# Key-value sums on two 64-column tiles of the array, with the work around the last sum put in another order

## The chip, the cores and the metric

The kernel runs on all eight cores of one Trainium2 chip. Each core computes one element of the batch, and the cores exchange nothing. A core has TensorE (PE: matmuls, with a weight load, PEld, ahead of each), VectorE (DVE), ScalarE (ACT), GpSimd (POOL) and a queue that issues DMAs (SP). The engines run side by side, each in its own program order, and wait for one another by semaphores. The metric is the device time of the slowest core in microseconds (us).

## What is computed

An input of 8 x 1024 x 128 goes through a linear-attention encoder of four layers and then through a gated network with ternary weights. Cut to what this case needs (`DK` is 8, there are 16 heads, `L` is 4 layers):

```python
def _linear_attention(q, k, v):
    qp = jax.nn.elu(q) + 1.0
    kp = jax.nn.elu(k) + 1.0
    kv = jnp.einsum('bshd,bshm->bhmd', kp, v)
    ksum = jnp.sum(kp, axis=1)
    z = 1.0 / (jnp.einsum('blhd,bhd->blh', qp, ksum) + EPS_ATTN)
    return jnp.einsum('blhd,bhmd,blh->blhm', qp, kv, z)

def _encoder_layer(x, ...):
    h = _layernorm(x, ln1_s, ln1_b)
    q, k, v = h @ Wq + bq, h @ Wk + bk, h @ Wv + bv      # each as 16 heads of 8
    x = x + (_linear_attention(q, k, v) @ Wo + bo)
    h = _layernorm(x, ln2_s, ln2_b)
    return x + (jax.nn.relu(h @ W1 + b1) @ W2 + b2)
```

`kv` is needed only where the head of the key equals the head of the value: 16 blocks of 8 x 8 on the diagonal of a 128 x 128 product.

## The kernel before

The residual `xc` lies with its 128 features on the partitions and 1024 tokens along the row. Tokens are worked on in four segments (`s`, 256 tokens, two chunks of 128 each) or two tiles (`t`, 512 tokens). Most products are made exact enough by splitting each operand into a high and a low part (`hhi`, `hlo`, `whi`, `wlo`, type fp32r); the key-value sums, the folds, the sums of squares and the denominators are plain fp32 matmuls, each of which the profile records as two MATMULs.

The layers are called 0 to 3 here. A layer's attention half runs as follows, and the order on every engine is the order in which the code is written:

- ScalarE turns the variance of each segment into its reciprocal root (`act_ln_var`, L468, then `act_rstd`, L473); VectorE multiplies (`hhi`, L320; `hf`, L330; for the last segment on the bank, L327, and its `hlo`, L337, on VectorE too; the other `hlo` on GpSimd).
- TensorE makes keys and values of a segment (`pe_kv_hi`, L615 and L616, `pe_kv_lo`, L624) and the queries of a tile (`pe_q_hi`, L640 and L641, `pe_q_lo`, L647).
- ScalarE takes the exponential of the keys (`act_key`, L479), copies the values (`act_value`, L485) and takes the exponential of the queries (`act_q`, L491). VectorE finishes keys (`dve_kp`, L347) and queries (`dve_qp`, L353).
- `pe_kvsum` (L657) adds up, over the eight chunks of tokens, `kp` (128 columns, the stationary operand) against `v` with two columns of ones behind it (130 columns moving), into bank 2. Only with the last chunk do the sums count: `kvsum_mm`.
- `dve_kv_masks` (L361, L362) takes the column of key sums into `kbc` and the diagonal blocks into `kvm`. `pe_den` (L666) makes a segment's denominator from `kbc` and `qp`; ScalarE inverts it (`act_ln_den`, L498, `act_rz`, L504); VectorE scales the queries (`dve_qz`, L377).
- `kvm` is transposed (`pe_kvt`, L673), copied (`dve_kvt`, L367), multiplied with Wo (`pe_m`, L679) and copied again (`dve_kvo`, L372); `pe_out` (L685) and `dve_add_attn` (L382) end the half.

Work that is not the attention's is laid between: `pe_fold(l + 1, 0)` (L589, two matmuls of 192 columns that fold the next layer's norm into its weights; `dve_fold_add`, L297, takes the result), and the preparation of the gated network's weights in eleven slots of 512 columns: `act_f_hi` (L517) and `pool_f_lo` (L553) split a slot, `dve_low_max` (L401) reduces its low part.

Of the kernel before, what the change touches and what calls it, by code (L numbers as in the profile page):

```python
# [8 lines left out]
F32 = mybir.dt.float32  # L9
# [15 lines left out]
SC = SEG // P  # L25
KB = HID // P
WARM_UP, KEEP_WARM = 11, 8
DK = D // H
# [41 lines left out]
def encoder_ffn(nc, x, consts, embed, wpack, vecs, brow, fpack, out):  # L70
    with ExitStack() as ctx:
        def sb(name, shape, dt=F32, to=ctx):
            return to.enter_context(nc.sbuf_tensor(name, shape, dt))
# [32 lines left out]
        rsum = sb("rsum", [P, 1 + KB], F32, lay)  # L106
        qp, kp, v = sb("qp", [P, T], F32, lay), sb("kp", [P, CH, D], F32, lay), sb("v", [P, CH, D + 2], F32, lay)
        emb, qz = sb("emb", [P, T], F32, lay), sb("qz", [P, T], F32, lay)
# [104 lines left out]
        def values(s):  # L213
            return bank(KEYVALUE[s]).rearrange("p (c d) -> p c d", d=2 * D)[:, :, D:2 * D]

# [139 lines left out]
        def dve_kv_masks(l):  # L355

            dve = nc.vector
            dve.wait_ge(kvsum_mm, l + 1)
            if l == 0:
                dve.wait_ge(cst_in, 16)  # L360
            dve.tensor_tensor(kbc[:, :], mask, bank(KVSUM)[:, D:D + 1].broadcast_to([P, P]), ALU.mult).then_inc(kbc_done, 1)  # L361
            dve.tensor_tensor(kvm[:, :], bank(KVSUM)[:, 0:D], mask, ALU.mult).then_inc(kvm_done, 1)  # L362

# [117 lines left out]
        def act_value(l, s):  # L481
            act = nc.scalar
            act.wait_ge(kv_mm, SEGS * l + s + 1)
            after(act, kvsum_mm, l)
            act.activation(v[:, s * SC:(s + 1) * SC, 0:D], values(s), ACT.Copy).then_inc(v_done, 1)  # L485

# [162 lines left out]
        def pe_kvsum(l, s):  # L649

            pe = nc.tensor
            if l == 0 and s == 0:
                pe.wait_ge(v_set, 1)
            pe.wait_ge(kp_done, SEGS * l + s + 1)
            pe.wait_ge(v_done, SEGS * l + s + 1)
            for c in seg_chunks(s):
                last = pe.matmul(bank(KVSUM)[:, 0:D + 2], kp[:, c, :], v[:, c, :], start=c == 0, stop=c == CH - 1)  # L657
            if s == SEGS - 1:
                last.then_inc(kvsum_mm, 1)
# [391 lines left out]
        with nc.Block() as block:  # L1051
# [48 lines left out]
            def _(pool):  # L1100
                pool.memset(ones[:, :], 1.0).then_inc(ones_set, 1)
                pool_eye()
                pool.memset(v[:, :, D:D + 2], 1.0).then_inc(v_set, 1)
                pool.memset(half_neg[:, :], -0.5)
# [5 lines left out]
                for l in range(L):  # L1110
                    new = f_slots(l - 1) if l > 0 else ()
                    lo(pool, 2 * l, 0)
                    lo(pool, 2 * l, 1)
                    lo(pool, 2 * l, 2)
                    pool_centre(l)
                    if l == 0:
                        pool_w1_lo(0)
                    pool_w2_lo(l)
                    pool_f_lo(new[2:])
                    pool_square(2 * l + 1, 2)  # L1120
                    pool_square(2 * l + 1, 3)
                    lo(pool, 2 * l + 1, 0)
                    lo(pool, 2 * l + 1, 1)
                    lo(pool, 2 * l + 1, 2)
                    lo(pool, 2 * l + 1, 3)
                    if l < L - 1:
                        pool_qkv_lo(l + 1)
                        pool_w1_lo(l + 1)
                        pool_f_lo(f_slots(l)[:2])
# [10 lines left out]
            def _(act):  # L1140
# [9 lines left out]
                for l in range(L):  # L1150
# [10 lines left out]
                    act_rstd(2 * l, 2)  # L1161
                    act_ln_var(2 * l, 3)
                    act_key(l, 0)
                    act_rstd(2 * l, 3)
                    act_value(l, 0)
# [13 lines left out]
                    if l > 0:  # L1179
                        act_f_hi(f_slots(l - 1)[2:])  # L1180
                    act_ln_den(l, 0)
# [14 lines left out]
                    act_ln_var(n, 2)  # L1196
                    act_rstd(n, 2)
                    act_ln_var(n, 3)
                    act_rstd(n, 3)
# [57 lines left out]
            def _(dve):  # L1257
# [19 lines left out]
                for l in range(L):  # L1277
# [34 lines left out]
                    dve_kp(l, 2)  # L1312
                    dve_kp(l, 3)
                    dve_qp(l, 1)
                    dve_kv_masks(l)
                    if l < L - 1:
                        dve_fold_add(l + 1, 0)
                    dve_kvt(l)
                    dve_low_max(new[:1])
                    dve_qz(l, 0)  # L1320
                    dve_kvo(l)
                    dve_qz(l, 1)
# [3 lines left out]
                    dve_qz(l, 3)  # L1326
                    dve_add_attn(l, 2)
                    dve_add_attn(l, 3)
                    for s in range(SEGS):
# [65 lines left out]
            def _(pe):  # L1395
# [13 lines left out]
                for l in range(L):  # L1409
# [17 lines left out]
                    pe_kv_lo(l, 2)  # L1427
                    pe_kv_hi(l, 3)
                    pe_q_hi(l, 1)
                    pe_kv_lo(l, 3)  # L1430
                    pe_q_lo(l, 1)
                    if l == 0:
                        pe_constants()
                    for s in range(SEGS):
                        pe_kvsum(l, s)
                    if l < L - 1:
                        pe_fold(l + 1, 0)
                    pe_den(l, 0)
# [93 lines left out]
```

## Time and profile before

| | us |
|---|---|
| median of 3 runs | 189.57 (189.45 to 190.18) |
| the profiled execution | 189.74 |
| its span on the slowest core (core 1) | 188.0 |
| PE busy | 174.1 (93%) |
| DVE busy | 144.2 (77%) |
| ACT busy | 127.4 (68%) |
| POOL busy | 71.8 (38%) |

The profiled execution's own time is 1.74 us more than its span from the first instruction to the last. In the timeline a line can stand for several instructions in a row; its first number is the start of the first in us, its second the time from that start to the end of the last. The end of a matmul holds the pipeline's latency, so in a row of matmuls the next one starts before the last ends. What stands in brackets is the time the engine was idle before, and what ended it. In the chain of waits the first number is where a piece starts on the chain and the second how long it holds the chain.

### The profile page before, as it was taken

Reading aid. Unit: us, or ns where it says so; the run is one execution under the profiler, and the core shown is the slowest. Engines: PE = TensorE matmul, PEld = TensorE weight load, DVE = VectorE, ACT = ScalarE, POOL = GpSimd, SP = SyncE. Lnnn points to the kernel's source line nnn. Section 1 sums busy time; section 2 is a strip of 40 time slices with the busy share of each in tenths; the row PEclk is TensorE's granted clock in tenths of the full one; section 3 lists DMA queues with packets and bytes.
Section 4 is the critical chain, followed back from the end, with each engine's and each line's share of the span. In section 5 each row is a group of like instructions: output and inputs, shape, how many; then the busy total and the mean of one; then the engine's idle time right before and its main releaser. Section 6 shows DMA issues by size and latency. Waiting matters only on the chain.

```text
span 188.0 us, 3092 instructions; the slowest of 8 cores (186.1 to 188.0 us)
## 1 busy us (share of the span) xinstructions
PE 174.1 (93%) x964; PEld 144.7 (77%) x964; DVE 144.2 (77%) x370; ACT 127.4 (68%) x314; POOL 71.8 (38%) x96
## 2 busy tenths in 40 slices
PE   7989999999999899999999999998789889999970
PEld 7978878878978779978898859896566658888850
DVE  6875887997887998887989788969679384554354
ACT  2557677867877847877877777457362389998461
POOL 2453437385556385556387526000352020000020
PEclk9999999999999999999999999999699999999999
DMA  4999531000050000000000000000000000000011
GB/s 109 255 318 326 203 105 64 4 0 2 0 165 6 2 0 0 2 3 0 0 0 3 2 0 0 3 0 5 0 0 0 0 2 0 3 0 0 0 54 58
DMA packets 2904, 7.97 MB, mean 42 GB/s; under 512 B 452, under 2 KB 1220, under 8 KB 2760
## 3 DMA queue, kind: packets, MB, share of 16 engines
q1 hardware_dynamic: 2744, 7.75, 13.5%
q8 instruction: 8, 0.13, 0.3%
q14 instruction: 8, 0.07, 0.1%
q10 hardware_dynamic: 144, 0.02, 0.1%
HBM read 7.25 MB, written 0.52 MB: 41 GB/s over the span
## 4 chain that ended last, share of the span: by engine, by line
PE 68%; DVE 20%; ACT 7%; issue 2%; POOL 1%; DVEq 0%; ACTq 0%; POOLq 0%
PE bank L878 9%; PE bank L601 8%; PE bank L881 8%; DVE alo L388 5%; PE bank L657 4%; PE bank L685 4%; PE bank L589 4%; PE bank L559 4%; PE bank L666 3%; PE bank L707 3%; PE bank L708 2%; PE bank L632 2%; PE bank L630 2%; PE bank L631 2%; DVE xt L837 2%
## 5 line engine op out<-in xcount | busy, mean ns | idle before, releaser
L337 POOL TENSOR_TENSOR hlo<-hf,hhi 127x256 fp32r<-127x256 f32 x28 | 20.6, 740 | 15.3 <-DVE hf L330 14.4
L537 POOL TENSOR_TENSOR wlo<-wall,whi 128x512 fp32r<-128x512 f32 (+1 forms) x12 | 14.3, 1195 | 17.9 <-ACT whi L434 17.9
L320 DVE TENSOR_TENSOR hhi<-xc,bank 127x256 fp32r<-127x256 f32 x32 | 13.4, 419 | 8.6 <-ACT bank L473 8.2
L468 ACT ACTIVATE bank<-bank 128x256 f32<-128x256 f32 x32 | 11.7, 366 | 12.1 <-PE bank L601 11.8
L601 PE MATMUL bank<-sq,ones 128*128 128x256 f32 x64 | 19.0, 399 | 1.0 <-ACT sq L449 0.8
L388 DVE SCALAR_TENSOR_TENSOR alo<-bank,ahi 128x512 fp32r<-128x512 f32 x32 | 19.5, 677 | 0.0
L510 ACT ACTIVATE ahi<-bank 128x512 fp32r<-128x512 f32 x32 | 16.5, 604 | 3.6 <-PE bank L716 3.6
L878 PE MATMUL bank<-ahi,fhi 128*128 128x512 f32 x40 | 16.1, 404 | 2.4 <-POOL alo L929 0.8
L449 ACT ACTIVATE sq<-xc 128x256 f32<-128x256 f32 x27 | 10.9, 415 | 10.2 <-DVE xc L394 6.3
L707 PE MATMUL bank<-hhi,whi 128*128 128x256 f32 x64 | 17.1, 304 | 0.1
L630 PE MATMUL bank<-ahi,whi 128*128 128x256 f32 (+1 forms) x48 | 16.5, 343 | 0.5 <-DVE alo L388 0.5
L881 PE MATMUL bank<-alo,fhi 128*128 128x512 f32 x40 | 15.6, 391 | 0.0
L708 PE MATMUL bank<-hhi,wlo 128*128 128x256 f32 x64 | 15.6, 279 | 0.0
L631 PE MATMUL bank<-ahi,wlo 128*128 128x256 f32 (+1 forms) x48 | 15.3, 318 | 0.0
L632 PE MATMUL bank<-alo,whi 128*128 128x256 f32 (+1 forms) x48 | 15.3, 318 | 0.0
L553 POOL TENSOR_TENSOR flo<-fw,fhi 128x512 fp32r<-128x512 f32 x11 | 13.9, 1281 | 0.0
L967 ACT ACTIVATE g<-bank,vec 128x512 f32<-128x512 f32 x16 | 11.5, 717 | 3.4 <-PE bank L881 3.4
L601 PEld LDWEIGHTS bank<-sq,ones 128*128 128x128 f32 x64 | 10.2, 188 | 4.5 <-ACT sq L449 3.0
L707 PEld LDWEIGHTS bank<-hhi,whi 128*128 128x128 f32 x64 | 12.0, 188 | 1.5 <-DVE hf L330 0.8
L878 PE MATMUL bank<-ghi,fhi 128*128 128x512 f32 x32 | 12.6, 395 | 0.0
L881 PE MATMUL bank<-glo,fhi 128*128 128x512 f32 x32 | 12.6, 392 | 0.0
L473 ACT ACTIVATE bank<-bank 128x256 f32<-128x256 f32 x32 | 12.0, 374 | 0.7
(159 smaller groups left out, 490.7 us busy)
## 6 DMA issues: line engine op xcount, KB each, us to landing
fw<-fpack SPq DMA_DIRECT2D x1, 2816.0 KB, 17.2
wall<-wpack SPq DMA_DIRECT2D x3, 448.0 KB, 3.6
wall<-wpack SPq DMA_DIRECT2D x4, 320.0 KB, 5.8
xt<-x SPq DMA_DIRECT2D x2, 256.0 KB, 4.6
emb<-embed SPq DMA_DIRECT2D x2, 256.0 KB, 5.4
out<-ob SPq DMA_DIRECT2D x4, 128.0 KB, 2.1
wall<-wpack SPq DMA_DIRECT2D x1, 256.0 KB, 6.8
wall<-wpack SPq DMA_DIRECT2D x1, 192.0 KB, 4.8
```

The source lines that it names most:

```text
L337: engine.tensor_tensor(feats(hlo)[:, seg(s)], product, feats(hhi)[:, seg(s)], ALU.subtract).then_inc(lo_done[s], 1)
L388: dve.scalar_tensor_tensor(alo[:, m, tile(t)], bank(4 * t + m), 0.0, ahi[:, m, tile(t)], ALU.max, ALU.subtract).then_inc(rlo_done, 1)
L510: act.activation(ahi[:, m, tile(t)], bank(4 * t + m), ACT.Relu).then_inc(rhi_done, 1)
L537: pool.tensor_tensor(wlo[:, l % 2, cols], wall[:, l % 2, cols], whi[:, l % 2, cols], ALU.subtract).then_inc(done, 1)
L601: pe.matmul(rstd(j, s), ones[:, :], sq[:, seg(s)], start=True, stop=True).then_inc(var_done, 1)
L630: pe.matmul(out_ap, lhi, rhi, start=start, stop=False)
L631: pe.matmul(out_ap, llo, rhi, start=False, stop=False)
L632: return pe.matmul(out_ap, lhi, rlo, start=False, stop=stop)
L707: pe.matmul(o, whi[:, l % 2, w1_cols(m)], hhi[:, seg(s)], start=s % SPT == 0, stop=False)
L708: pe.matmul(o, wlo[:, l % 2, w1_cols(m)], hhi[:, seg(s)], start=False, stop=False)
L878: pe.matmul(out_ap, fhi[:, w], xh, start=start, stop=False)
L881: return pe.matmul(out_ap, fhi[:, w], xl, start=False, stop=stop)
```

## The change

The layout of `v` becomes two halves of 64 features with two columns of ones behind each. A key-value sum of a chunk becomes two matmuls: the first 64 key features (stationary, 64 columns) against the first 64 value features and the ones (66 columns moving), into partitions 0 to 63 of the bank, and the same for the second halves, into partitions 64 to 127. So 16 instructions of 64 x 66 stand for 8 of 128 x 130. The masks read the two halves by a broadcast. The orders around it change with it:

- TensorE: keys and values of the fourth segment in full before the second tile's queries; the first half of the fold ahead of the last segment's sums, the second behind them (not in layer 3, which has no fold).
- VectorE: the masks ahead of the second tile's `qp`; `kvt` ahead of the fold's addition; `kvo` ahead of the first `qz`; one `lomax` reduction from ahead of `qz` to between the last two additions.
- ScalarE: the last segment's `rstd` ahead of the first keys; the fourth slot's `fhi` from behind `whi` of W2 to behind the third `rstd` of the second norm.
- GpSimd: the fourth slot's `flo` to behind the next layer's `wlo` of query, key and value weights.

```diff
+HALF = D // 2
+VC = HALF + 2
...
-        qp, kp, v = sb("qp", [P, T], F32, lay), sb("kp", [P, CH, D], F32, lay), sb("v", [P, CH, D + 2], F32, lay)
+        qp, kp, v = sb("qp", [P, T], F32, lay), sb("kp", [P, CH, D], F32, lay), sb("v", [P, CH, 2, VC], F32, lay)
...
-            return bank(KEYVALUE[s]).rearrange("p (c d) -> p c d", d=2 * D)[:, :, D:2 * D]
+            return bank(KEYVALUE[s]).rearrange("p (c two h d) -> p c two h d", two=2, h=2, d=HALF)[:, :, 1]
+
+        def half(h):
+
+            return slice(h * HALF, (h + 1) * HALF)
...
-            dve.tensor_tensor(kbc[:, :], mask, bank(KVSUM)[:, D:D + 1].broadcast_to([P, P]), ALU.mult).then_inc(kbc_done, 1)
-            dve.tensor_tensor(kvm[:, :], bank(KVSUM)[:, 0:D], mask, ALU.mult).then_inc(kvm_done, 1)
+            dve.tensor_tensor(kbc[:, :], mask, bank(KVSUM)[:, HALF:HALF + 1].broadcast_to([P, P]), ALU.mult).then_inc(kbc_done, 1)
+            sums = bank(KVSUM)[:, 0:HALF].rearrange("p (o d) -> p o d", o=1).broadcast_to([P, 2, HALF])
+            dve.tensor_tensor(kvm[:, :].rearrange("p (h d) -> p h d", h=2), sums, mask.rearrange("p (h d) -> p h d", h=2),
+                              ALU.mult).then_inc(kvm_done, 1)
...
-            act.activation(v[:, s * SC:(s + 1) * SC, 0:D], values(s), ACT.Copy).then_inc(v_done, 1)
+            act.activation(v[:, s * SC:(s + 1) * SC, :, 0:HALF], values(s), ACT.Copy).then_inc(v_done, 1)
...
             for c in seg_chunks(s):
-                last = pe.matmul(bank(KVSUM)[:, 0:D + 2], kp[:, c, :], v[:, c, :], start=c == 0, stop=c == CH - 1)
+                for h in range(2):
+                    last = pe.matmul(bank(KVSUM)[half(h), 0:VC], kp[:, c, half(h)], v[:, c, h, :], start=c == 0, stop=c == CH - 1)
...
-                    pool_f_lo(new[2:])
+                    pool_f_lo(new[2:3])
...
                         pool_qkv_lo(l + 1)
+                        pool_f_lo(new[3:])
                         pool_w1_lo(l + 1)
...
+                    act_rstd(2 * l, 3)
                     act_key(l, 0)
-                    act_rstd(2 * l, 3)
...
-                        act_f_hi(f_slots(l - 1)[2:])
+                        act_f_hi(f_slots(l - 1)[2:3])
...
                     act_rstd(n, 2)
+                    if l > 0:
+                        act_f_hi(f_slots(l - 1)[3:])
                     act_ln_var(n, 3)
...
                     dve_kp(l, 3)
+                    dve_kv_masks(l)
                     dve_qp(l, 1)
-                    dve_kv_masks(l)
+                    dve_kvt(l)
                     if l < L - 1:
                         dve_fold_add(l + 1, 0)
-                    dve_kvt(l)
-                    dve_low_max(new[:1])
+                    dve_kvo(l)
                     dve_qz(l, 0)
-                    dve_kvo(l)
...
                     dve_add_attn(l, 2)
+                    dve_low_max(new[:1])
                     dve_add_attn(l, 3)
...
                     pe_kv_hi(l, 3)
+                    pe_kv_lo(l, 3)
                     pe_q_hi(l, 1)
-                    pe_kv_lo(l, 3)
                     pe_q_lo(l, 1)
...
-                    for s in range(SEGS):
+                    for s in range(SEGS - 1):
                         pe_kvsum(l, s)
                     if l < L - 1:
-                        pe_fold(l + 1, 0)
+                        pe_fold(l + 1, 0, range(1))
+                    pe_kvsum(l, SEGS - 1)
+                    if l < L - 1:
+                        pe_fold(l + 1, 0, range(1, 2))
```

TensorE in layer 2, from the fourth segment's keys to the first transpose, before (`bank<-hlo,whi` and `bank<-hhi,...` at 512 columns are the queries, `bank<-v,kp` the sums, `bank<-wall,fold` the fold, `bank<-qp,kbc` the first denominator):

```order
L615 MATMUL bank<-whi,hhi 128x256
L616 MATMUL bank<-wlo,hhi 128x256
L640 MATMUL bank<-hhi,whi 128x512
L641 MATMUL bank<-hhi,wlo 128x512
L624 MATMUL bank<-whi,hlo 128x256 x2
L647 MATMUL bank<-hlo,whi 128x512
L657 MATMUL bank<-v,kp 128x130 x8
L589 MATMUL bank<-wall,fold 128x192 x2
L666 MATMUL bank<-qp,kbc 128x256
L673 MATMUL bank<-eye,kvm 128x128
```

and after, in the same place (the line numbers are those of the changed kernel):

```order
L623 MATMUL bank<-whi,hhi 128x256
L624 MATMUL bank<-wlo,hhi 128x256
L632 MATMUL bank<-whi,hlo 128x256 x2
L648 MATMUL bank<-hhi,whi 128x512
L649 MATMUL bank<-hhi,wlo 128x512
L655 MATMUL bank<-hlo,whi 128x512
L666 MATMUL bank<-v,kp 64x66 x12
L597 MATMUL bank<-wall,fold 128x192
L666 MATMUL bank<-v,kp 64x66 x4
L597 MATMUL bank<-wall,fold 128x192
L675 MATMUL bank<-qp,kbc 128x256
L682 MATMUL bank<-eye,kvm 128x128
```

The low part of the keys moved ahead of three query matmuls, and one half of the fold moved in between the third and the fourth segment's sums, so that TensorE goes over from 128 to 64 stationary columns twice and back twice.

VectorE in layer 1, from the finished keys to the last addition, before:

```order
L347 SCALAR_TENSOR_TENSOR kp<-kp,bank 128x256 x2
L353 SCALAR_TENSOR_TENSOR qp<-qp,bank 128x512
L361 TENSOR_TENSOR kbc<-cst,bank 128x128
L362 TENSOR_TENSOR kvm<-bank,cst 128x128
L297 TENSOR_TENSOR wall<-bank,br 128x384
L367 COPY kvt<-bank 128x128
L401 TENSOR_REDUCE lomax<-flo 128x1
L377 TENSOR_TENSOR qz<-qp,bank 128x256
L372 COPY kvo<-bank 128x128
L377 TENSOR_TENSOR qz<-qp,bank 128x256 x2
L382 SCALAR_TENSOR_TENSOR xc<-bank,cent,xc 128x256 x2
```

and after:

```order
L353 SCALAR_TENSOR_TENSOR kp<-kp,bank 128x256 x2
L367 TENSOR_TENSOR kbc<-cst,bank 128x128
L369 TENSOR_TENSOR kvm<-bank,cst 128x128
L359 SCALAR_TENSOR_TENSOR qp<-qp,bank 128x512
L375 COPY kvt<-bank 128x128
L303 TENSOR_TENSOR wall<-bank,br 128x384
L380 COPY kvo<-bank 128x128
L385 TENSOR_TENSOR qz<-qp,bank 128x256 x3
L390 SCALAR_TENSOR_TENSOR xc<-bank,cent,xc 128x256 x2
L385 TENSOR_TENSOR qz<-qp,bank 128x256
L390 SCALAR_TENSOR_TENSOR xc<-bank,cent,xc 128x256
L409 TENSOR_REDUCE lomax<-flo 128x1
```

The masks went ahead of `qp`, `kvt` ahead of the fold's addition, `kvo` ahead of all `qz`, and the reduction behind the third addition.

## Rows read from the trace of the kernel before

**Rows 1.** The page: span, busy time of the engines, chain by engine.

```profile
span 188.0 us, 3092 instructions; the slowest of 8 cores (186.1 to 188.0 us)
PE 174.1 (93%) x964; PEld 144.7 (77%) x964; DVE 144.2 (77%) x370; ACT 127.4 (68%) x314; POOL 71.8 (38%) x96
PE 68%; DVE 20%; ACT 7%; issue 2%; POOL 1%; DVEq 0%; ACTq 0%; POOLq 0%
```

**Rows 2.** The chain of waits in layer 2: start, us, engine and line.

```profile
77.01 1.92 PE bank L657 x16
78.93 0.65 PE bank L589 x4
79.58 0.43 PE bank L666 x2
```

**Rows 3.** The timeline of layer 2, from the last rstd to the masks.

```profile
74.41 0.40 ACT L473 ACTIVATE bank<-bank 128x256 f32<-128x256 f32 x1
...
74.83 0.42 DVE L320 TENSOR_TENSOR hhi<-xc,bank 127x256 fp32r<-127x256 f32 x1 [0.20 <-ACT bank L473]
...
76.24 0.45 ACT L485 ACTIVATE v<-bank 128x256 f32<-128x256 f32 x1
...
76.85 2.08 PE L657 MATMUL bank<-v,kp 128*128 128x130 f32 x16
...
77.30 0.74 DVE L347 SCALAR_TENSOR_TENSOR kp<-kp,bank 128x256 f32<-128x256 f32 x2
...
78.00 0.69 DVE L353 SCALAR_TENSOR_TENSOR qp<-qp,bank 128x512 f32<-128x512 f32 x1
...
78.96 0.29 DVE L361 TENSOR_TENSOR kbc<-cst,bank 128x128 f32<-128x128 f32 x1 [0.27 <-PE bank L657]
```

**Rows 4.** The timeline of layer 2, from the first denominator to the scaled queries.

```profile
79.41 0.59 PE L666 MATMUL bank<-qp,kbc 128*128 128x256 f32 x2
...
80.05 0.37 ACT L498 ACTIVATE bank<-bank 128x256 f32<-128x256 f32 x1 [0.53 <-PE bank L666]
...
81.28 0.28 DVE L372 COPY kvo<-bank 128x128 f32<-128x128 f32 x1
...
82.35 0.42 DVE L377 TENSOR_TENSOR qz<-qp,bank 128x256 f32<-128x256 f32 x1 [0.23 <-ACT bank L504]
```

**Rows 5.** The timeline of layer 3, around the sums.

```profile
103.82 2.07 PE L657 MATMUL bank<-v,kp 128*128 128x130 f32 x16
...
104.26 0.74 DVE L347 SCALAR_TENSOR_TENSOR kp<-kp,bank 128x256 f32<-128x256 f32 x2
...
105.93 0.29 DVE L361 TENSOR_TENSOR kbc<-cst,bank 128x128 f32<-128x128 f32 x1 [0.27 <-PE bank L657]
...
106.27 0.70 PE L666 MATMUL bank<-qp,kbc 128*128 128x256 f32 x2 [0.38 <-DVE kbc L361]
```

**Rows 6.** The timeline elsewhere: a first matmul, weight loads before two-column matmuls.

```profile
58.76 0.47 PE L707 MATMUL bank<-hhi,whi 128*128 128x256 f32 x1
...
59.07 0.28 PE L708 MATMUL bank<-hhi,wlo 128*128 128x256 f32 x1
...
123.66 0.53 PEld L772 LDWEIGHTS bank<-ones,sq 128*128 128x128 f32 x4
```

**Rows 7.** The timeline of layer 1: gaps that moved work goes into.

```profile
56.41 0.48 DVE L382 SCALAR_TENSOR_TENSOR xc<-bank,cent,xc 128x256 f32<-128x256 f32 x1 [0.52 <-PE bank L685]
...
59.15 0.37 ACT L468 ACTIVATE bank<-bank 128x256 f32<-128x256 f32 x1 [0.85 <-PE bank L601]
...
62.89 0.68 DVE L401 TENSOR_REDUCE lomax<-flo 128x1 f32<-128x512 f32 x1
...
65.62 1.17 ACT L517 ACTIVATE fhi<-fw 128x512 fp32r<-128x512 f32 x2
...
65.84 1.30 POOL L537 TENSOR_TENSOR wlo<-wall,whi 128x512 fp32r<-128x512 f32 x1 [3.27 <-ACT whi L434]
```

More of the change, by code:

```diff
@@ L1102, in _ @@
                 pool_eye()
-                pool.memset(v[:, :, D:D + 2], 1.0).then_inc(v_set, 1)
+                pool.memset(v[:, :, :, HALF:VC], 1.0).then_inc(v_set, 1)
                 pool.memset(half_neg[:, :], -0.5)
```

## The prediction

> **What bounds the kernel now.** First the page: TensorE is busy for 174.1 of 188.0 us and holds 68% of the chain that ended last, VectorE 20% [rows 1]. A share says nothing of one stage, so next comes the chain of waits inside the attention half of layer 2. There the reader sees TensorE alone, link after link: 1.92 us in the key-value sums, 0.65 in the fold, then the denominators [rows 2]. Third, the timeline of that stage: the sums stand there as 16 records from 76.85, 2.08 us to the end of the last [rows 3]. In layers 0 to 2 the fold hides the wait for `kbc`; in layer 3, which has no fold, TensorE stands idle for 0.38 us before the first denominator [rows 5]. So what this stage is worth is read from one instant, the start of `kbc`: 78.96 in layer 2, 105.93 in layer 3. All that follows hangs on it.
>
> **One record now.** A record lasts about 0.275 us and the next starts (2.08 - 0.275) / 15 = 0.120 us after it [rows 3]; so 0.155 us of each is pipeline. By the first denominator, 0.59 us for two records of 256 columns of which the last lasts 0.38, a column costs about 0.00083 us [rows 4]; the chain gives the same pitch, 0.43 for two [rows 2]. Then 130 columns are 0.108, and 0.012 comes on top. For 66 columns I get 0.055 + 0.01 = 0.065 us a record. Weight loads of 128 columns before matmuls of only two come every (0.53 - 0.19) / 3 = 0.113 us, 0.19 being one load [rows 6], so they are about as dense as the matmuls are now; that a load of 64 columns takes half is my assumption.
>
> **The sums on two tiles.** 16 records become 32. Whether the two halves run side by side no row shows, so I bound it: 16 x 0.065 = 1.04 us for all sums if they do, 32 x 0.065 = 2.08 if they take turns, 32 x 0.113 = 3.62 if a load costs the same at 64 columns. I take side by side: the halves use other columns of the array, other partitions of the bank and other weights, and loads already run beside matmuls (144.7 us of loads within the same span as 174.1 of matmuls [rows 1]).
>
> **Going over between widths.** No row shows TensorE changing its column width. Below it costs nothing. Above, the pipeline empties (0.155) and the first matmul waits for its own load: after a gap it lasts 0.47 instead of 0.28 us, 0.19 more [rows 6], so 0.35 together. I take 0.1, half of that 0.19, since the nearest row is that of a first matmul and the load is of half width. Three such changes stand ahead of `kbc` in layers 0 to 2 (in, out to the fold, in again), one in layer 3. The Trainium skill bears on this, "TensorEngine Tiling (Array Packing)", section "Key Properties": a change of tiling mode, not merely of tile, drains the engine. What that would be by the rows is the 0.35; it is the third rival.
>
> **The keys arrive earlier.** On ScalarE the last `rstd` (0.40 us) goes ahead of the first keys' exponential; `hhi` of the last segment waits for it (idle 0.20) [rows 3] and starts 0.19 earlier, which is all the reduction in front of it allows. VectorE then runs without a gap to the finished keys, so segment 2's keys are ready at 77.48 and segment 3's at 77.85 instead of 77.67 and 78.04 (two of them in 0.74 from 77.30) [rows 3]. TensorE gets the low part of the last keys about when it wants it; I book +0.06 for the start of the sums, 76.91.
>
> **Layer 2, step by step.** Width change: 77.01. Segments 0 and 1, 8 pairs: 77.53. Segment 2 must wait for its keys, 77.48 and 0.06 for the semaphore: 77.54 to 77.80. Change, 77.90. Half of the fold, two of four records of 0.65 [rows 2]: 78.23. Change, 78.33. Segment 3, 4 pairs: 78.59. Pipeline and semaphore 0.19: `kbc` at 78.78 instead of 78.96, **-0.18**. Second term: the first denominator started 0.45 after `kbc` because the other half of the fold was in front of it (79.41 - 78.96); in layer 3, without it, 0.34 (106.27 - 105.93) [rows 3 to 5]. Now half the fold, 0.33, ends inside that 0.34: **-0.11**. It reaches the end because ScalarE works its eight logarithms and exponentials in one run from the first denominator on (80.05), and VectorE waits 0.23 for that run before the third `qz` [rows 4]. Together -0.29; layers 0 and 1 have the same shape: 3 x -0.29 = -0.87.
>
> **Layer 3.** One change: 103.82 + 0.06 + 0.1 = 103.98; segments 0 and 1 to 104.50; segment 2 waits for keys at 104.26 + 0.37 - 0.17 + 0.06 = 104.52, to 104.78; segment 3 for keys at 105.00 - 0.17 + 0.06 = 104.89, to 105.15; `kbc` at 105.34 instead of 105.93 [rows 5]: **-0.59**. The way out is hidden by the wait for `kbc`.
>
> **What is booked at nothing.** `qp` of the second tile (0.69) behind the masks: it ends about 1.1 us after `kbc` starts, and the third denominator, behind two others and the transpose, wants it at 1.3; were TensorE faster there, this would be next. `kvo` ahead of the first `qz`: the first output is about 0.2 us later against `kbc`, but the additions wait for ScalarE's run as before. One `lomax` reduction (0.68) goes into a gap of 0.52 ahead of the last addition [rows 7]: up to 0.16 a layer in 1 to 3, covered by 0.1 to 0.2 us of fold in front of W1 in layers 1 and 2, so +0.05 at most, in layer 3. One `fhi` (half of 1.17) goes into ScalarE's gap of 0.85, one `flo` (about 1.28) into GpSimd's of 3.27 [rows 7]; if those gaps shrank, the last norm and W1's low weights would be late by the rest. No DMA is issued elsewhere than before. The masks and the copy of `v` handle as many elements as before.
>
> **Sum.** -0.87 - 0.59 = -1.46. The profiled execution has 189.74, the median is 189.57, 0.17 lower: 189.57 - 1.46 = **188.1 us**. With no cost for a width change and 0.055 a record it is 187.2; with 0.2 a change, 188.9. The skill's "TensorE: Matmul & The Clock Gate", "Part 3: Packing small matmuls", measured 2.38 times for three column tiles; an estimate by that ratio for two tiles (1.6) makes a pair 0.08 us, and the sum about 189.0.
>
> **Rivals.**
>
> 1. *The halves take turns* (the side that is slower). Place: the sums; price: 0.065 a record, 32 in a row. Layer 2: 77.01, 78.05, 78.57, fold to 79.00, 79.10 to 79.62, `kbc` 79.81, +0.85 - 0.11 = +0.74; layer 3, 103.98 + 2.08 + 0.19 = 106.25, +0.32. In all +2.5, **192.1**; without a cost for changes +1.5, 191.1. It decides against the change once a pair costs more than about 0.09 us. For it: each half needs its own load, and today's pitch (0.120) lies hardly above that of loads alone (0.113). Against it: the two tiles share no column.
> 2. *The load does not halve*: 3.62 us of sums, `kbc` 2.1 later in layer 2 and 1.75 in layer 3, 3 x 2.0 + 1.75: **197.3**. For it only that no row has a load narrower than 128 columns.
> 3. *Side by side, but each change empties the array* (the skill's rule above): 0.35 each. Layer 2: 77.26, 77.78, 78.04, fold 78.39 to 78.72, 79.07 to 79.33, `kbc` 79.52, +0.56 - 0.11; layer 3: -0.47. 3 x 0.45 - 0.47 = +0.9, **190.5**. For it: the fold was put between, which doubles the changes. Against it: in a row of alternating shapes nothing of the kind shows today.
> 4. *Nothing is gained on the path*: the masks are early, but ScalarE's run or the keys end last anyway. Then **189.6**. Against it: in layers 0 to 2 every link there is TensorE.
>
> **How the numbers follow.** Forecast 0.56 (187.2 to 188.9, most of it below 188.6), rival 1 0.20, rival 2 0.05, rival 3 0.14 (189.0 to 190.6), rival 4 0.05. Forecast, rivals 3 and 4 and the lower part of rival 1 make 8 in 10: 187.1 to 191.6; the forecast's own range is 187.2 to 188.9. A measurement of this kernel can tell about 0.5% from no change, that is below 188.6 or above 190.5. Faster: 0.53. Within: 0.19. Slower: 0.28, from rivals 1 and 2 and the top of 3.
>
> **What would show it.** Right: 128 records of 64 x 66 whose starts come in pairs, some 0.03 us apart on average; 12 instructions in about 0.8 us; `kbc` of layer 3 idle before for less time and 0.6 us earlier against the start of the sums; the denominator 0.34 after `kbc` in every layer. Rival 1: starts 0.06 apart, the sums near 2 us. Rival 2: 0.11 apart. Rival 3: a hole of 0.2 us or more at each of the changes. A `lomax` that ends after the output matmul it stands before, or an idle third denominator waiting for `qp`, would show a cost that I booked at nothing. The forecast is wrong if 66 columns cost much more than half of 130.

## The result, and the profile after

The changed kernel is slightly slower: 191.41 us median of 22 runs against 190.10 of 22 runs of the kernel before beside it. Six of its runs and two of the others fell into a slower state of the chip; without them it is 191.02 against 190.10, and the ratio is 1.0048, with a 95% interval of 1.0029 to 1.0068. The forecast was 188.1, faster by 0.8%. The sign was wrong, and the time lies outside the forecast's own range (187.2 to 188.9); it lies within the wider one that was opened for the rivals (187.1 to 191.6). The profiled execution took 191.43 us.

The page of the changed kernel, on its slowest core, against [rows 1]:

```profile
span 189.7 us, 3224 instructions; the slowest of 8 cores (186.8 to 189.7 us)
PE 172.1 (91%) x1028; PEld 141.1 (74%) x1028; DVE 144.6 (76%) x370; ACT 127.2 (67%) x314; POOL 72.0 (38%) x96
PE 61%; DVE 22%; ACT 9%; issue 3%; DMA 3%; POOL 0%; DVEq 0%; ACTq 0%
```

TensorE does less (172.1 us instead of 174.1) with 64 matmul records more, yet the span is 1.7 us longer, and TensorE's share of the chain fell from 68 to 61%. Some 3 of these 7 points say nothing of the change: here the chain begins with a DMA (3%), and so it does on core 0 of the kernel before, though not on its slowest. The rest went to VectorE (20 to 22%) and ScalarE (7 to 9%), so something other than matmuls got in front.

The slowest core's span is a poor ruler for a change of this size. Before, the first `hhi` starts between 11.74 and 13.24 us, by core, which is when the first data are there; after, between 11.73 and 12.93. And some cores have a granted clock of 0.5 (1.2 GHz) for 3.4 us where the gated network begins, four of eight before and five after. The stretch from the first `hhi` to the reduction of the flag (`flag<-bank`, behind the fourth layer) has neither: on the eight cores it is 111.43 to 111.55 us before and 112.57 to 112.89 after. I use it as the ruler, cut at the starts of a few VectorE instructions and summed over the four layers. Each column is the core with the shortest stretch; the last two columns are experiments told below.

| from the start of ... to the start of ... | before | after | before_with_tiles | tiles_fold_parted |
|---|---|---|---|---|
| first `hhi`, last `hhi` of the first norm | 16.21 | 15.52 | 16.30 | 15.55 |
| ..., first `kp` | 5.43 | 5.41 | 5.43 | 5.41 |
| ..., `kbc` | 12.67 | 12.97 | 11.24 | 11.38 |
| ..., first addition to `xc` | 14.91 | 15.00 | 15.43 | 14.89 |
| ..., last addition | 8.60 | 8.89 | 8.60 | 8.60 |
| ..., last `hhi` of the second norm | 14.09 | 14.34 | 14.05 | 14.09 |
| ..., first `alo` | 10.39 | 11.40 | 10.41 | 10.39 |
| ..., next layer's first `hhi`, or the flag | 29.14 | 29.07 | 29.11 | 29.13 |
| sum | 111.4 | 112.6 | 110.6 | 109.4 |

One line holds almost the whole loss, +1.01 us between the last `hhi` and the first `alo`, and it comes from layer 1 alone (3.53 before, 4.54 after). The rest nearly cancels: -0.69, +0.30, +0.09, +0.29, +0.25.

**The line that costs 1 us.** VectorE in layer 1, changed kernel:

```profile
62.76 0.99 DVE L288 TENSOR_SCALAR fold<-diff,vec 128x127 f32<-128x127 f32 x1
63.68 0.14 DVE L289 COPY fold<-vec 128x1 f32<-128x1 f32 x1
63.74 1.34 DVE L295 TENSOR_SCALAR br<-br,eye 128x256 f32<-128x256 f32 x1
65.00 0.67 DVE L409 TENSOR_REDUCE lomax<-flo 128x1 f32<-128x512 f32 x1
65.60 0.67 DVE L396 SCALAR_TENSOR_TENSOR alo<-bank,ahi 128x512 fp32r<-128x512 f32 x1
```

and GpSimd in the same stretch:

```profile
62.66 1.02 POOL L545 TENSOR_TENSOR wlo<-wall,whi 128x384 fp32r<-128x384 f32 x1
63.63 1.30 POOL L561 TENSOR_TENSOR flo<-fw,fhi 128x512 fp32r<-128x512 f32 x1
66.94 1.31 POOL L545 TENSOR_TENSOR wlo<-wall,whi 128x512 fp32r<-128x512 f32 x1 [2.01 <-ACT whi L442]
```

The addition to `br` (128 x 256, 0.34 us before) is held until the moved `flo` ends (63.63 + 1.30 = 64.93) and ends at 65.08. Above it the same thing stands once more, and stood there before the change too. The kernel before, layer 1, VectorE and GpSimd:

```profile
61.22 0.45 DVE L282 TENSOR_SCALAR fold<-diff,vec 128x127 f32<-128x127 f32 x1
61.66 0.99 DVE L282 TENSOR_SCALAR fold<-diff,vec 128x127 f32<-128x127 f32 x1
62.63 0.34 DVE L289 TENSOR_SCALAR br<-br,eye 128x256 f32<-128x256 f32 x1
...
60.85 0.74 POOL L337 TENSOR_TENSOR hlo<-hf,hhi 127x256 fp32r<-127x256 f32 x1 [0.88 <-DVE hf L330]
61.55 1.01 POOL L537 TENSOR_TENSOR wlo<-wall,whi 128x384 fp32r<-128x384 f32 x1
```

Two equal instructions take 0.45 and 0.99 us. The second ends at 62.65, 0.09 behind `wlo` (62.56). The first ends at 61.67, 0.08 behind GpSimd's `hlo` (61.59), so its 0.45 is hardly its undisturbed length either. VectorE's `lomax` and `alo` behind them run as always. `alo` is what TensorE waits for in the second half of the layer.

**The sums.** TensorE in layer 2, changed kernel, for [rows 3]:

```profile
78.06 0.50 PE L632 MATMUL bank<-whi,hlo 128*128 128x256 f32 x2
...
78.87 0.39 PE L655 MATMUL bank<-hlo,whi 128*128 128x512 f32 x1
...
79.18 0.75 DVE L353 SCALAR_TENSOR_TENSOR kp<-kp,bank 128x256 f32<-128x256 f32 x2
79.19 0.92 PE L666 MATMUL bank<-v,kp 128*64 128x66 f32 x24
...
80.04 0.59 PE L597 MATMUL bank<-wall,fold 128*128 128x192 f32 x2
...
80.56 0.45 PE L666 MATMUL bank<-v,kp 128*64 128x66 f32 x8
80.95 0.59 PE L597 MATMUL bank<-wall,fold 128*128 128x192 f32 x2
81.06 0.29 DVE L367 TENSOR_TENSOR kbc<-cst,bank 128x128 f32<-128x128 f32 x1 [1.14 <-PE bank L666]
...
81.41 0.70 PE L675 MATMUL bank<-qp,kbc 128*128 128x256 f32 x2
```

With a record of 0.222 us, 24 of them in 0.92 start (0.92 - 0.222) / 23 = 0.030 us apart. That is about a quarter of a record's distance before, which is 0.11: the 0.120 of the prediction holds a wait for keys, and in run 3 below 12 records of 128 x 130 take 1.50, (1.50 - 0.275) / 11 = 0.111. In single records the starts come in pairs, 0.007 apart, the next pair 0.058 later. At the prediction's price of a column two records of 66 in turn would need 0.11, so the two halves run side by side. And yet `kbc` starts 81.06 - 79.19 = 1.87 us after the sums begin, where it was 2.11 before. The chain of waits shows what is between, against [rows 2]:

```profile
79.26 0.85 PE bank L666 x24
80.11 0.52 PE bank L597 x2
80.63 0.38 PE bank L666 x8
81.02 0.52 PE bank L597 x2
81.54 0.57 PE bank L675 x2
```

The fold, 0.65 us for four records before, now takes 0.52 for two.

### The profile page after: what moved, and what is told of

It reads as the page before. It is cut to its first block, busy times and chain, and to the rows that moved or that the text cites. A ratio compares the mean times of both kernels' runs of the same rounds, so it can differ in the third digit from the quotient of the medians.

```text
span 189.7 us, 3224 instructions; the slowest of 8 cores (186.8 to 189.7 us)
## 1 busy us (share of the span) xinstructions
PE 172.1 (91%) x1028; PEld 141.1 (74%) x1028; DVE 144.6 (76%) x370; ACT 127.2 (67%) x314; POOL 72.0 (38%) x96
## 4 chain that ended last, share of the span: by engine, by line
PE 61%; DVE 22%; ACT 9%; issue 3%; DMA 3%; POOL 0%; DVEq 0%; ACTq 0%
PE bank L887 9%; PE bank L609 8%; PE bank L890 8%; DVE alo L396 5%; PE bank L597 3%; PE bank L694 3%; DMA vec<-vecs 3%; PE bank L716 3%; PE bank L675 3%; PE bank L717 2%; PE bank L666 2%; PE bank L640 2%; PE bank L638 2%; PE bank L639 2%; DVE xt L846 2%
```

## The experiments

All ratios are to the kernel before, run on the same chip beside each. "The stretch" is the shortest over the cores from the first `hhi` to the flag.

**1. slot_behind_w1.** The changed kernel with:

```diff
                         pool_qkv_lo(l + 1)
-                        pool_f_lo(new[3:])
                         pool_w1_lo(l + 1)
+                        pool_f_lo(new[3:])
```

> The changed kernel with one line moved: on GpSimd the fourth slot's flo goes behind the next layer's w1 low part instead of ahead of it, so that it no longer runs while VectorE adds to br (the TENSOR_SCALAR br<-br,eye, 1.33 us in the changed kernel's layer 1, 0.34 before). Theory A (the two engines shut each other out there): that instruction takes 0.34 again, the first alo of layer 1 starts 1.0 us earlier against the last hhi, and the kernel is 1.0 us faster than the changed one, 0.9995 of the kernel before. Rival B (the loss comes from the two column tiles and their width changes): no change against the changed kernel, 1.005 of the kernel before.

Measured: ratio 1.0028 (1.0010 to 1.0045), stretch 111.8. VectorE's two instructions in layer 1:

```profile
62.04 0.99 DVE L288 TENSOR_SCALAR fold<-diff,vec 128x127 f32<-128x127 f32 x1
...
63.01 0.34 DVE L295 TENSOR_SCALAR br<-br,eye 128x256 f32<-128x256 f32 x1
```

The addition to `br` is back at 0.34, and last `hhi` to first `alo` in layer 1 at 3.53. The second `fold` still takes 0.99 beside `wlo`, as in the kernel before. So theory A holds for this line: 1.0 us. Of it 0.8 stays in the stretch, since in layer 3 first `hhi` to last `hhi` got 0.23 us longer (3.67 to 3.90). The trace has the reason, GpSimd again (the first `hhi` of layer 3 starts at 98.50):

```profile
98.59 1.29 POOL L561 TENSOR_TENSOR flo<-fw,fhi 128x512 fp32r<-128x512 f32 x1
99.82 1.44 POOL L343 TENSOR_TENSOR hlo<-hf,hhi 127x256 fp32r<-127x256 f32 x2
...
102.40 0.42 DVE L326 TENSOR_TENSOR hhi<-xc,bank 127x256 fp32r<-127x256 f32 x1 [0.24 <-ACT bank L481]
```

A `flo` now runs on into layer 3, and the first `hlo` behind it starts 1.32 us after the first `hhi`, where it was 0.90 in the changed kernel. TensorE's sums of squares stand behind the matmul that reads this `hlo`, and so the last `rstd` and the last `hhi` come 0.23 later. The ratio moved by 0.0020 instead of the 0.0053 expected, and 0.9995 lies outside its interval; 0.2 us of what is missing is this new wait; the rest is no more than the two intervals, from separate sets of runs, leave open. The instruction and the stretch are the firmer reading.

**2. before_with_slot.** The kernel before with:

```diff
-                    pool_f_lo(new[2:])
+                    pool_f_lo(new[2:3])
...
                         pool_qkv_lo(l + 1)
+                        pool_f_lo(new[3:])
                         pool_w1_lo(l + 1)
...
-                        act_f_hi(f_slots(l - 1)[2:])
+                        act_f_hi(f_slots(l - 1)[2:3])
...
                     act_rstd(n, 2)
+                    if l > 0:
+                        act_f_hi(f_slots(l - 1)[3:])
                     act_ln_var(n, 3)
```

> The kernel before with only the fourth slot's fhi and flo moved to their new places. Theory A: VectorE's addition to br in layer 1 takes about 1.3 us instead of 0.34, the first alo comes 1.0 us later, the kernel is 1.0 us slower, ratio 1.005. Rival B: nothing changes, 1.000.

Measured: ratio 1.0097 (1.0070 to 1.0124), stretch 112.4, 0.9 longer than before. VectorE:

```profile
64.63 1.34 DVE L289 TENSOR_SCALAR br<-br,eye 128x256 f32<-128x256 f32 x1
```

GpSimd:

```profile
64.52 1.29 POOL L553 TENSOR_TENSOR flo<-fw,fhi 128x512 fp32r<-128x512 f32 x1
```

One moved slot, no tiles, and the same 1.34 us; last `hhi` to first `alo` in layer 1 is 4.54 again. That settles the cause of the +1.01. The ratio stands for 1.8 us, 0.9 more than the stretch shows. The slowest core of the profiled execution, core 4, started its first `hhi` at 14.17; whether that explains it is open.

**3. orders_wide_sums.** The changed kernel with the layout of `v`, the sums and the masks as before:

```diff
-                for h in range(2):
-                    last = pe.matmul(bank(KVSUM)[half(h), 0:VC], kp[:, c, half(h)], v[:, c, h, :], start=c == 0, stop=c == CH - 1)
+                last = pe.matmul(bank(KVSUM)[:, 0:D + 2], kp[:, c, :], v[:, c, :], start=c == 0, stop=c == CH - 1)
```

> The changed kernel in all its orders, but with the sums as before: 8 matmuls of 128 x 130 instead of 16 of 64 x 66. Theory A (tiles are run side by side, 0.030 us a record, and are worth their width changes): 0.120 us a record, kbc 0.5 us later after the first kp in layers 0 to 2 and 0.75 in layer 3, so 2.3 us slower than the changed kernel, 1.017 of the kernel before. Rival B (the tiles are what costs): as fast as the kernel before or faster, 0.999 or less.

Measured: ratio 1.0129 (1.0096 to 1.0163), stretch 114.0. First `kp` to `kbc` is 3.50 us in layer 1 (3.15 with tiles, 2.92 in the kernel before) and 3.17 in layer 3 (2.56 and 2.92). The orders alone cost 2.6 us; the tiles earn 1.4 of it back. Rival B falls. The price is smaller than the 2.3 us expected because no width changes are paid, which cost more than was thought. Sums and fold in layer 2:

```profile
79.52 1.50 PE L663 MATMUL bank<-v,kp 128*128 128x130 f32 x12
...
80.86 0.49 PE L595 MATMUL bank<-wall,fold 128*128 128x192 f32 x2
81.19 0.61 PE L663 MATMUL bank<-v,kp 128*128 128x130 f32 x4
```

Here the fold's two records take 81.19 - 80.86 = 0.33 us and the sums follow at once. With tiles the same step is 0.52 (80.04 to 80.56). The 0.19 more is shared by two changes: 0.10 lies between the fold's own two records, whose first takes longer right behind the sums (0.59 for both, 80.95, against 0.49 here), and 0.09 lies behind them, on the way to 64 columns. By single records of the changed kernel, each change costs:

- queries to the first sums: 79.19 less 78.87 and 0.23 is 0.09, and the first pair of sums holds up the next by 0.05: 0.14;
- sums to fold, both times: 80.04 less 79.89 and 0.05 is 0.10, and the first record's 0.10: 0.20;
- fold to sums: 0.09 and the first pair's 0.05: 0.14.

Three of them stand ahead of `kbc`, together 0.48 a layer. The sums give 16 x 0.111 - 16 x 0.058 = 0.85 back, so the tiles gain 0.37 behind the first `kp`; the table of single layers has 3.49 against 3.14 in layer 2, 0.35.

**4. before_with_tiles.** The kernel before, all its orders, with only the tiles (the same edit the other way round, with the masks and `v` of the changed kernel):

> The kernel before in all its orders, with only the sums on two 64-column tiles. Theory A: the last segment's sums now wait for its keys; kbc 0.37 us earlier after the first kp, the first denominator 0.3 earlier in layers 0 to 2 (the fold stands whole in front of it) and 0.37 in layer 3, in all 1.3 us faster than the kernel before, 0.993. Rival B: slower than the kernel before, 1.002 or more.

Measured: ratio 0.9934 (0.9911 to 0.9957), stretch 110.6. In layer 2:

```profile
76.10 1.60 PE L666 MATMUL bank<-v,kp 128*64 128x66 f32 x32
76.45 0.74 DVE L353 SCALAR_TENSOR_TENSOR kp<-kp,bank 128x256 f32<-128x256 f32 x2
77.15 0.69 DVE L359 SCALAR_TENSOR_TENSOR qp<-qp,bank 128x512 f32<-128x512 f32 x1
77.63 0.92 PE L597 MATMUL bank<-wall,fold 128*128 128x192 f32 x4
77.75 0.28 DVE L367 TENSOR_TENSOR kbc<-cst,bank 128x128 f32<-128x128 f32 x1
...
78.38 0.59 PE L675 MATMUL bank<-qp,kbc 128*128 128x256 f32 x2
```

The 32 records now wait for the keys: side by side they would be done in about 1 us. `kbc` is 0.37 us earlier behind the first `kp`, as expected, and the first denominator starts 0.63 behind `kbc`, held by the whole fold. The part that was to pay pays; what went with it undid it.

**5. tiles_rstd_first.** before_with_tiles with:

```diff
+                    act_rstd(2 * l, 3)
                     act_key(l, 0)
-                    act_rstd(2 * l, 3)
```

> The kernel before with the two tiles and one order of the change: ScalarE's rstd of the last segment ahead of the first keys' exponential. Theory A (each term stands by itself and adds up): the last hhi comes 0.17 us earlier in every layer and the finished keys with it, so 0.6 to 0.7 us less than tiles alone from the first hhi to the flag (110.6 on undisturbed cores), 109.9, about 0.990 of the kernel before. Rival B (TensorE or ScalarE takes it back further on): 110.5, 0.993.

Measured: ratio 0.9916 (0.9888 to 0.9944), stretch 110.3, neither A nor quite B. The last `hhi` comes 0.17 to 0.21 earlier in every layer, but first `kp` to `kbc` is 2.77 us in layers 1 and 2 instead of 2.56 and 2.58, which takes it all back; only layer 0 keeps it. VectorE shows where:

```profile
76.19 0.89 DVE L353 SCALAR_TENSOR_TENSOR kp<-kp,bank 128x256 f32<-128x256 f32 x2
```

Two `kp` take 0.89 us from the first's start instead of 0.74: the second waits for the keys of the last segment, whose low part stands behind two query matmuls on TensorE. Run 9 tests this.

**6. tiles_masks_first.** before_with_tiles with `dve_kv_masks(l)` ahead of `dve_qp(l, 1)`:

```diff
+                    dve_kv_masks(l)
                     dve_qp(l, 1)
-                    dve_kv_masks(l)
```

> The kernel before with the two tiles and one order of the change: VectorE's masks ahead of the second tile's qp. With tiles alone kbc starts just where qp ends (2.56 us behind the first kp, keys 1.97 + qp 0.69 = 2.66 less the overlap). Theory A (with tiles VectorE, no longer TensorE, ends last ahead of kbc): kbc 0.2 us earlier, which reaches the first denominator only in layer 3, since the whole fold stands in front of it in the others: 0.2 us in all, 0.992. Rival B (the sums still end last): kbc unchanged, 0.993.

Measured: ratio 0.9941 (0.9915 to 0.9967), stretch 110.6. First `kp` to `kbc` is 2.56 to 2.59 us in layers 1 to 3, as without it. Rival B holds: VectorE was just in time.

**7. slot_w1_fold_whole.** slot_behind_w1 with the fold whole again:

```diff
-                    for s in range(SEGS - 1):
+                    for s in range(SEGS):
                         pe_kvsum(l, s)
                     if l < L - 1:
-                        pe_fold(l + 1, 0, range(1))
-                    pe_kvsum(l, SEGS - 1)
-                    if l < L - 1:
-                        pe_fold(l + 1, 0, range(1, 2))
+                        pe_fold(l + 1, 0)
```

> The changed kernel with its fourth slot's flo behind w1's low part (as in slot_behind_w1), and the fold whole behind the sums again, not split around the last one. Theory A (the split puts half a fold and two width changes, 0.13 and 0.19 us, ahead of the last sums): kbc 0.58 us earlier behind the first kp in layers 0 to 2, the first denominator 0.38 earlier, 1.1 us in all against slot_behind_w1, 0.997 of the kernel before. Rival B (the split pays, since half of the fold is hidden in the wait for the last keys): slower than slot_behind_w1, 1.004 or more.

Measured: ratio 0.9954 (0.9935 to 0.9972), stretch 110.6, 1.1 less than slot_behind_w1. First `kp` to `kbc` went from 4.12, 3.13 and 3.14 us to 3.55, 2.56 and 2.56; `kbc` to the first addition from 3.75 to 3.94. Theory A, in both terms. This is the second cause of the miss: the split costs 0.38 us in each of three layers.

**8. slot_w1_qz_first.** slot_behind_w1 with:

```diff
-                    dve_kvo(l)
+                    dve_low_max(new[:1])
                     dve_qz(l, 0)
+                    dve_kvo(l)
...
                     dve_add_attn(l, 2)
-                    dve_low_max(new[:1])
```

> The changed kernel with its fourth slot's flo behind w1's low part, and VectorE's first qz ahead of kvo again with the lomax reduction in front of it, as in the kernel before. Theory A (the late first output pushes TensorE's outputs together with the fold between them, and lomax delays the last addition): from the first addition to the last 2.15 us instead of 2.29 in layers 1 and 2, from there to the last hhi 3.57 instead of 3.71 in layer 0, 0.4 us in all against slot_behind_w1, 1.001. Rival B (these places have slack): nothing changes, 1.003.

Measured: ratio 1.0009 (0.9991 to 1.0027), stretch 111.9, against 111.8: no gain. The first addition to the last went from 2.29 to 2.16 us in layers 1 and 2, and from the last addition to the last `hhi` from 3.71 to 3.56 in layer 0, as theory A had it. But in layers 1 and 2 `kbc` to the first addition grew from 3.75 to 3.86 and the last addition to the last `hhi` from 3.57 to 3.71. So theory A's sum is wrong in the stretch. The ratio is the one that theory A expected, but its interval overlaps that of slot_behind_w1 and can't tell the two. VectorE in layer 2, where `kbc` starts at 82.24, shows why these two lines grew:

```profile
82.65 0.68 DVE L359 SCALAR_TENSOR_TENSOR qp<-qp,bank 128x512 f32<-128x512 f32 x1
...
83.64 0.55 DVE L303 TENSOR_TENSOR wall<-bank,br 128x384 f32<-128x384 f32 x1
84.10 0.67 DVE L409 TENSOR_REDUCE lomax<-flo 128x1 f32<-128x512 f32 x1
84.69 0.41 DVE L385 TENSOR_TENSOR qz<-qp,bank 128x256 f32<-128x256 f32 x1
```

With the masks ahead of `qp`, `qp` stands behind `kbc` and fills the time that the fold's addition had. Addition and reduction then end one after the other, and the first `qz` starts 2.45 us behind `kbc`; in the kernel before it was 2.00 (80.96 - 78.96), and the first output follows at 3.12 instead of 2.66. Layer 0 has no reduction and layer 3 no addition, and there `kbc` to the first addition is back at 3.72. So the masks' new place, the fold's addition and the reduction do not fit ahead of the first `qz` together.

**9. tiles_keys_early.** tiles_rstd_first with:

```diff
-                    pe_q_hi(l, 1)
                     pe_kv_lo(l, 3)
+                    pe_q_hi(l, 1)
```

> tiles_rstd_first with one more order of the change: on TensorE the fourth segment's keys and values in full before the second tile's queries. Theory A (with rstd early the last keys wait for TensorE's low part, which stands behind two query matmuls of 512 columns; the two orders are worth something only together): first kp to kbc 2.56 us again in layers 1 to 3 instead of 2.77, with the last hhi still 0.17 to 0.20 earlier; 110.0 from the first hhi to the flag, 0.989 to 0.990 of the kernel before. Rival B (the restart behind the last hlo eats it): 110.4, 0.992.

Measured: ratio 0.9918 (0.9889 to 0.9946), stretch 109.9, 0.4 less than tiles_rstd_first. First `kp` to `kbc` is 2.61 in layers 1 and 2. The stretch follows theory A to 0.1 us; the ratio can't tell 0.4 us. The early `rstd` pays only with the keys in full ahead of the queries; these without the early `rstd` weren't tried.

**10. tiles_fold_parted.** tiles_keys_early with half of the fold behind the last denominator:

```diff
                     if l < L - 1:
-                        pe_fold(l + 1, 0)
+                        pe_fold(l + 1, 0, range(1))
...
                     pe_den(l, 3)
+                    if l < L - 1:
+                        pe_fold(l + 1, 0, range(1, 2))
...
                     dve_kv_masks(l)
-                    if l < L - 1:
-                        dve_fold_add(l + 1, 0)
...
                     dve_add_attn(l, 2)
+                    if l < L - 1:
+                        dve_fold_add(l + 1, 0)
```

> tiles_keys_early with half of the next layer's fold left between the sums and the first denominator and half put behind the last denominator, and VectorE's addition of the fold between the last two attention additions. Theory A (the whole fold, 0.65 us, is longer than the wait for kbc and holds up ScalarE's run from the first denominator on): kbc to the first addition 3.75 us instead of 3.9 in layers 0 to 2, 0.4 to 0.5 us in all, of which VectorE's addition may take back 0.1 a layer; 109.7, 0.987. Rival B (what is moved behind is late there): 110.2 or more.

Measured: 187.32 us median, ratio 0.9863 (0.9837 to 0.9888), stretch 109.4. It beats both kernels: 1.4% less than before. Of these 2.6 us the stretch shows 2.0; where the rest lies is open. In layer 2:

```profile
75.66 1.24 PE L666 MATMUL bank<-v,kp 128*64 128x66 f32 x32
...
76.83 0.59 PE L597 MATMUL bank<-wall,fold 128*128 128x192 f32 x2
77.01 0.28 DVE L367 TENSOR_TENSOR kbc<-cst,bank 128x128 f32<-128x128 f32 x1
77.34 0.70 PE L675 MATMUL bank<-qp,kbc 128*128 128x256 f32 x2
```

The denominator is 0.33 behind `kbc` instead of 0.6, and `kbc` to the first addition 3.72 to 3.73 us in every layer. VectorE's addition of the fold cost nothing between the last two additions (2.15 us).

**11. tiles_parted_masks.** The same with the masks ahead of the second tile's `qp` (the edit of 6).

> tiles_fold_parted with the masks ahead of the second tile's qp. Theory A (with the keys early and the fold out of the way, qp on VectorE ends last ahead of kbc): kbc up to 0.1 us earlier a layer, 109.4. Rival B (the last sums still end last, as tiles_masks_first showed at 2.56 us with and without): no change against tiles_fold_parted.

Measured: ratio 0.9872 (0.9842 to 0.9902), stretch 109.3. First `kp` to `kbc` 2.56 instead of 2.61 in layers 1 to 3, so 0.1 us of the stretch in all; the ratio doesn't tell the two apart. With the masks first and the reduction ahead of the first `qz`, as in run 8, but the fold's addition moved away, the first `qz` starts 1.99 us behind `kbc` and the first addition 3.72 to 3.73: here the masks' new place costs nothing.

## Why the prediction was wrong, point by point

- **The step that failed first** is in "What is booked at nothing": one `flo` "(about 1.28) into GpSimd's" gap "of 3.27". The gap was there, and `wlo` behind it wasn't late. But the cover was checked on GpSimd alone. Beside the `flo` VectorE's addition to `br` took 1.34 us instead of 0.34, and VectorE sets the end of that stage. Price 1.0 us, shown by runs 1 and 2 from both sides. The trace of before held the warning: the second `fold` took 0.99 us beside `wlo` where the first took 0.45. No rival named this, and it is the largest single term of the miss. Moving the `flo` on behind `wlo` of W1 gives back 0.8 of it (run 1).
- **Side by side** was right: 0.058 us a pair where I had 0.065. Rivals 1 and 2 fall. The working was off in one place: the 0.120 of a record before holds the wait for segment 2's keys; at 0.111 the part on top of the columns is 0.003, not 0.012.
- **The width changes** were mis-sized: 0.1 each booked, 0.14, 0.20 and 0.14 measured. With 0.48 a layer instead of 0.30 they lie between the forecast and rival 3 (0.35 each, 1.05), nearer the forecast. (At 0.2 a change the prediction's own steps give 189.0, not the 188.9 of its range.)
- **The split of the fold**, which brought in two of the three changes, is the second step that failed. It was to hide half the fold in the wait for `kbc`; it costs 0.38 us in each of three layers (run 7).
- **The keys** were right: 0.19 booked in layers 0 to 2 and 0.17 in layer 3, 0.74 us in all; measured 0.69.
- **Layer 2 to `kbc`**, -0.18 booked in layers 0 to 2. Behind the first `kp` the forecast had no gain and no loss (2.93 against 2.92); measured is 3.14. The terms: the low part of the last keys, now behind a just finished `hlo`, restarts TensorE (0.50 us for two records, 0.40 before), and the sums begin 1.27 us behind the first `kp`, where I had 1.16 (+0.11); what the changes cost behind that start is 0.40 instead of 0.20 (+0.20); the cheaper pairs give back 0.10. So +0.21 eats the earlier keys.
- **The first denominator**, -0.11 a layer: a step that failed. It does start 0.11 earlier against `kbc`, but its first record now waits for `kbc` instead of following the fold and takes 0.1 us more (0.70 for two instead of 0.59), so it ends no earlier. Layer 3's denominator had the same 0.70 before [rows 5], and the prediction took only its start from there. `kbc` to the first addition is 3.75 instead of 3.73.
- **Layer 3**, -0.59: right in kind and nearly in size. -0.17 by the keys and 2.56 instead of 2.92 us to `kbc`, -0.53.
- **`kvo` and `lomax`**, +0.05 booked: from the first addition to the last `hhi` of the second norm it is +0.54 over four layers. The first output was booked 0.2 us later against `kbc`; it is 0.42 later in layer 0, which has no reduction (3.04 instead of 2.62), and that puts TensorE's outputs and the fold between them in one unbroken row. Run 8 shows that undoing both gets the time back only in layers 0 and 3: in layers 1 and 2 the masks ahead of `qp`, also booked at nothing, have taken the room. What each of the three costs by itself wasn't measured.
- **The sign.** I had judged the orders around the sums by whether each fitted into a gap, and the sums by themselves. Run 4 is the forecast's mechanism without the orders and is 0.66% faster; the orders take back more than that. That the bundle of small orders costs more than the tiles earn was not among the rivals.
- **The sum of the miss.** From -1.46 booked to +1.14 in the stretch are 2.6 us: 1.01 the `flo`, 0.69 the way from the first `kp` to `kbc`, 0.42 from there to the first addition, 0.54 from the first to the second norm's last `hhi`, 0.05 the keys, less 0.09 in the other lines. That 191.4 lies between 187.1 and 191.6 is luck: the range reached so high for rivals 1 and 3, and rival 1's turns and rival 3's 0.35 a change are not what the rows show.

## What to carry to other kernels

A gap on the engine that takes over a step is only half of its cover: look at what the neighbour engine does in the same microseconds, and whether it ever took longer than usual beside such a step. Do one part of a bundled change at a time; here the one structural part was worth 0.7%, and the orders added for its sake, taken together, made the whole slower, though some of them pay. When a stage's matmuls shrink, look at what stands between them and the wait: a half fold laid between two groups of narrow matmuls cost more than it hid, and laid behind the denominators it cost nothing.

## What the runs showed of the hardware

- GpSimd holds up some of VectorE's instructions. VectorE's `TENSOR_SCALAR` from one SBUF tensor to another, plain fp32, took 1.34 us instead of 0.34 beside GpSimd's `TENSOR_TENSOR`, and ended 0.15 us after it. `TENSOR_REDUCE` (`lomax`, 0.67 to 0.68 us) and the forms that read a bank (`alo`, 0.67 to 0.69) took the same beside a busy GpSimd as without, on all cores of the kernel before. The Trainium skill, "SBUF — State Buffer", section "Terms", says that the two share a port pair that one holds for a whole instruction while the other blocks fully. The trace agrees: the wait lasts to the end of the other instruction, not in proportion.
- fp32 matmuls of 64 stationary and 66 moving columns on different column halves start 0.030 us apart a record, in pairs 0.058 apart, where one of 128 x 130 needs 0.111.
- Going over from 128 to 64 stationary columns cost 0.14 us both times, going back to 128 cost 0.20 both times, with the slower first record counted in. The Trainium skill, "TensorEngine Tiling (Array Packing)", section "Key Properties", has the engine drain at such a change. The 0.35 us that I worked out for an emptied pipeline and a fresh load is about twice what the rows show.
